# Four graph layers on eight cores: a separate order of the woven steps for each engine

### What is the reference?

```python
h = jnp.maximum(_layernorm(x), 0.0); x = x + L0(h, adj)   # 8-head masked attention, relu, Wo
h = jnp.maximum(_layernorm(x), 0.0); x = x + L1(h, adj)   # 3 layers, below
h = jnp.maximum(_layernorm(x), 0.0); x = x + L2(h, adj)   # dense scores (h W + b) A (h W + b)^T, softmax, elu
h = jnp.maximum(_layernorm(x), 0.0); x = x + L3(h, adj)   # rank-1 scores, softmax, elu

# L1, for each of its 3 layers
scores = si[:, :, None] + sj[:, None, :] + attn_b[l]      # si, sj = x @ attn_w
scores = jnp.where(scores >= 0, scores, 0.2 * scores)
attn = jax.nn.softmax(jnp.where(mask, scores, -jnp.inf), axis=-1)
h = layernorm(x + attn @ x, g1[l], beta1[l])
x = layernorm(h + gelu(h @ W1[l] + b1[l]) @ W2[l] + b2[l], g2[l], beta2[l])
```

### Which lines change?

`ORDER` becomes a dictionary with one order for each of the four engines. All four have 456 steps, and each thread's own steps stay in sequence. A new assertion demands that every bank and buffer is taken by the threads in the same succession on all four engines. What the threads compute, and all waits and tiles, stay as they are.

```diff
--- before.py
+++ after.py
@@ -111,12 +111,30 @@
 
 
 
-ORDER = ("22220220202202022202220202222022220020202022020022210011011011011011011010101000",
-         "10000001000101001010000001001000011101111101111111101011111110001111111001000101",
-         "10100010111010111011010111000000001000100000000000000100001001101111111111101110",
-         "11011111111111010010010001011011000101011011101110011100000000100000010000000000",
-         "10010000010101111111111110111111111111011011011001001000001100000000001101101111",
-         "10110111111111010100001001000101100011111001101011111111")
+ORDER = {"tensor": ("22022222222022200220202022022222002202002022002020020201100011011101100110000000",
+            "10110011010111000001010010001000111011101111001111110111110010111111111100010001",
+            "10101000110100111111010111000000000000000000000011000100001001111101111111110101",
+            "11101101111101011100010001101011101010100111011110110100000000000000000000000110",
+            "01100000101011111111110111011111111101111011110000100001010000000001011111010111",
+            "00111110111110000011001100100111100011101101011111101011"),
+         "vector": ("22202222002022220222000022220002222022222022000222021000100110111001000111101001",
+            "10001001101100100001000101000000011110111101110110110011111111011011111101000101",
+            "01100100011101111001110000000100010000110001000100000010010000110111011011111101",
+            "10001111111111101111001100011011010010011011101101010100000010001000010000001000",
+            "00010100001101101111101111111111110100111111111001000011000100000100000101011111",
+            "11010111111111100100001001010001110011100110011011111111"),
+         "scalar": ("22222200222022220220222222202002200022002022202002000021001101110100100100001111",
+            "01000111101000100101000110110110100110000111110111110101111110011000111100101010",
+            "10110001111111000110000110000000010100101010000000010110100101000110111011111101",
+            "11110111000011101000011101011100110011101111101110000000000100000100010100100000",
+            "00010110110011110111111111001111111111000010011111101000010001000000001111001111",
+            "10110111111110011100001010001001110111001001110101111111"),
+         "gpsimd": ("22222020222222222000220022002220002202222002220022210011110001011001101100011010",
+            "01100000000110110111001001000000111000011100111100111110111011101001011011011101",
+            "01010110010000100100100000001010101001000110110000011001111100110011011010011111",
+            "00111000111111100011110111101010100100100101011011110000001000001110000011101010",
+            "00000001000110111001000011110100110000110111010000001101111101111110111101111101",
+            "11111101110110001001011110111111010010001110001010111101")}
 
 
 def build(nc, x, adj, Wq, Wk, Wv, Wo, attn_w, attn_b, W1, b1, W2, b2, g1, beta1, g2, beta2,
@@ -309,22 +327,29 @@
 
         heads_steps = steps(*["Y"] * ((LAST_STEP - FIRST_WOVEN) // WOVEN))
 
-        threads, done = [thread, thread, heads_steps], [0, 0, 0]
-        order = [int(c) for row in ORDER for c in row]
-        for s in order:
-            after = {0: done[2] > 0, 1: done[2] == len(heads_steps), 2: True}
-            assert after[s]
-            for o in range(len(threads)):
-                k = done[o]
-                if o != s and 0 < k < len(threads[o]):
-                    assert not set(threads[o][k - 1]) & set(threads[o][k]) & set(threads[s][done[s]])
-            done[s] += 1
-        assert done == [len(t) for t in threads]
-
-        def weave(later, heads):
+        def holders(order):
+
+            threads, done, held = [thread, thread, heads_steps], [0, 0, 0], {}
+            for s in order:
+                after = {0: done[2] > 0, 1: done[2] == len(heads_steps), 2: True}
+                assert after[s]
+                for o in range(len(threads)):
+                    k = done[o]
+                    if o != s and 0 < k < len(threads[o]):
+                        assert not set(threads[o][k - 1]) & set(threads[o][k]) & set(threads[s][done[s]])
+                for thing in threads[s][done[s]]:
+                    held.setdefault(thing, []).append((s, done[s]))
+                done[s] += 1
+            assert done == [len(t) for t in threads]
+            return held
+
+        orders = {engine: [int(c) for row in rows for c in row] for engine, rows in ORDER.items()}
+        assert all(holders(order) == holders(orders["tensor"]) for order in orders.values())
+
+        def weave(engine, later, heads):
 
             threads = [later(s) for s in range(STREAMS)] + [heads()]
-            for s in order:
+            for s in orders[engine]:
                 next(threads[s])
             assert all(next(t, None) is None for t in threads)
 
@@ -800,7 +825,7 @@
                     norm(s, 9, X[s])
                     yield from idle(2 + len(turn_steps) + 1 + len(rank1_steps) - 2 + len(tail_steps) + len(elu_steps))
 
-                weave(woven, heads)
+                weave("gpsimd", woven, heads)
 
             @block.tensor
             def _(pe):
@@ -1207,7 +1232,7 @@
                     yield from tail(s, USE_L3)
                     yield from idle(2)
 
-                weave(later, heads)
+                weave("tensor", later, heads)
 
             @block.scalar
             def _(act):
@@ -1463,7 +1488,7 @@
                     yield from tail(s, USE_L3)
                     yield from elu(s, 1)
 
-                weave(later, heads)
+                weave("scalar", later, heads)
 
             @block.vector
             def _(dve):
@@ -1867,7 +1892,7 @@
                     row_tile(NT - 1)
                     yield from elu(joined)
 
-                weave(later, heads)
+                weave("vector", later, heads)
 
 
 _INS = ["x", "adj", "L0_gnn_Wq", "L0_gnn_Wk", "L0_gnn_Wv", "L0_gnn_Wo", "L1_gnn_attn_w", "L1_gnn_attn_b",
```

### Where does the old version spend its time?

How to read it: one execution, slowest core, us unless ns; L and a number is a source line. 1 busy time by engine, 2 the same in 40 slices (tenths; PEclk the granted TensorE clock), 3 DMA queues, 4 the chain that set the end, 5 groups by cost and what they waited for, 6 DMA issues and landing times. The chain is left out here.

```text
span 435.8 us, 7701 instructions; the slowest of 8 cores (433.4 to 435.8 us)
## 1 busy us (share of the span) xinstructions
PE 376.1 (86%) x2674; PEld 241.6 (55%) x2674; DVE 313.1 (72%) x911; ACT 248.7 (57%) x452; POOL 109.2 (25%) x144
## 2 busy tenths in 40 slices
PE   6889998999799189999759999949999998989775
PEld 5433242264237066756647675738766675757664
DVE  5898764726536958487798767699647659879777
ACT  2415446544873383555857554767745535765785
POOL 4330330415200154360415452033120202021100
PEclk9989999999999769999989999997999999999899
DMA  8368879494000035000031200000000000000002
GB/s 218 120 137 219 257 144 236 53 150 138 2 2 2 0 49 146 0 2 2 0 97 12 40 0 2 0 2 0 3 2 0 2 2 1 2 0 2 3 0 98
DMA packets 22662, 23.35 MB, mean 54 GB/s; under 512 B 7120, under 2 KB 18528, under 8 KB 22368
## 3 DMA queue, kind: packets, MB, share of 16 engines
q1 hardware_dynamic: 18288, 19.57, 16.7%
q0 software_dynamic: 4208, 3.28, 5.5%
q10 hardware_dynamic: 128, 0.02, 0.0%
HBM read 22.96 MB, written 3.15 MB: 60 GB/s over the span
## 5 line engine op out<-in xcount | busy, mean ns | idle before, releaser
L1717 DVE TENSOR_TENSOR arena<-g_full,arena 128x512 f16<-128x512 f32 x48 | 33.2, 697 | 46.7 <-ACT g_full L1395 30.4
L1395 ACT ACTIVATE arena<-U,b_col 128x512 f16<-128x512 f32 x48 | 32.9, 686 | 48.3 <-PE U L442 40.5
L423 POOL TENSOR_TENSOR rstd<-ve,minus_half 128x4 f32<-128x4 f32 x20 | 20.9, 1046 | 156.6 <-DVE mean_neg L562 156.5
L1256 ACT ACTIVATE arena<-U 128x512 f32<-128x512 f32 x64 | 35.9, 595 | 31.8 <-PE U L835 31.8
L440 PE MATMUL Y<-weights_hi,arena 128*128 128x256 f16 x192 | 52.4, 273 | 1.8 <-DVE arena L1717 1.8
L442 PE MATMUL Y<-weights_hi,arena 128*128 128x256 f16 x192 | 52.4, 273 | 0.0
L441 PE MATMUL Y<-weights_lo,arena 128*128 128x256 f16 x192 | 52.4, 273 | 0.0
L440 PE MATMUL G<-arena 128*128 128x256 f16 x160 | 45.0, 281 | 2.8 <-DVE arena L1762 1.7
L441 PE MATMUL G<-arena 128*128 128x256 f16 x160 | 44.8, 280 | 0.0
L442 PE MATMUL G<-arena 128*128 128x256 f16 x160 | 44.7, 279 | 0.0
L440 PE MATMUL U<-hT_hi,weights_hi 128*128 128x512 f16 x112 | 43.2, 386 | 0.7 <-DVE hT_lo L1485 0.3
(11 more groups left out here) (272 smaller groups left out, 916.6 us busy)
## 6 DMA issues: line engine op xcount, KB each, us to landing
arena<-in_L_gnn_W SPq DMA_DIRECT2D x5, 1024.0 KB, 6.9
weights_hi<-in_L_gnn_W POOLq DMA_DIRECT2D x6, 512.0 KB, 8.2
qk_parts<-arena SPq DMA_DIRECT2D x8, 256.0 KB, 6.2
arena<-qk_parts SPq DMA_DIRECT2D x12, 128.0 KB, 3.4
x<-in_x SPq DMA_DIRECT2D x2, 512.0 KB, 7.5
z<-in_adj SPq DMA_DIRECT2D x1, 1024.0 KB, 9.9
probs<-in_adj SPq DMA_DIRECT2D x1, 1024.0 KB, 5.0
mask_self<-in_L_gnn_W SPq DMA_DIRECT2D x1, 1024.0 KB, 13.6
```

What stands on the lines that cost most here:

```text
L423: nc.gpsimd.tensor_tensor(rstd[:, s, :], ve[:, s, :], minus_half[:, :], ALU.pow)\
L1256: nc.scalar.activation(PT[:, i % (2 * HG), :], U[i % 2][:, :], ACT.Exp, scale=SCALE)\
L1395: nc.scalar.activation(dst, U[c % 2][:, :], ACT.Gelu, bias=b1_col[:, l, c:c + 1]).then_inc(g_ready[s], 1)
L1717: v.tensor_tensor(GL[:, c % RING, :], G32[:, c % 2, :], GH[:, c % RING, :], ALU.subtract)\
```

### How fast was the old version?

| what | value |
|---|---|
| time, median of 3 runs (lowest, highest) | 436.32 us (436.18, 437.24) |
| the profiled execution's span, slowest of 8 cores | 435.8 us (the others from 433.4) |
| TensorE matmul busy | 376.1 us, 86% |
| VectorE busy | 313.1 us, 72% |
| ScalarE busy | 248.7 us, 57% |
| GpSimd busy | 109.2 us, 25% |
| mean granted TensorE clock, die 0 and die 1 | 0.959 and 0.952 of full speed |

### What did the forecast say?

From about 118 us no engine was full all the time; VectorE's chain set the pace in the holes between feed-forwards. Starting at 436.3 us, minus 7.3 (waits), minus 1.5 (clock), plus 4.0 (new waits) gave 431.5 us, range 424 to 438.5.

### Faster or slower?

Change in run time: -0.38%.

The changed kernel takes 435.59 us (median of 11 runs, 434.55 to 437.22) against 436.78 us for the kernel before on the same chip (11 runs, 436.18 to 440.20). The ratio is 0.9962, with a 95% interval from 0.9945 to 0.9980: 0.4% faster, where 1.1% was forecast (431.5 us, range 424 to 438.5).

What follows compares the result with a forecast made beforehand.

Steps and rivals of the forecast that it cites:

- VectorE sets the pace where two threads change over: From about 118 us, at changes from aggregation to next scores: VectorE's score, statistics and low-part chain paces, TensorE holds still.
- The waits: TensorE's four largest waits, 9.1, 8.2, 6.5 and 5.3 us, all for VectorE, 29.1 us together: a quarter won, 7.3 us.
- the new waits: 4 us set against the gain, since a step moved forward on one engine delays the other thread there.
- The clock: At 150 to 160 us (0.50 of full clock) and 290 to 300 us (0.66), shorter holes shorten slow stretches: 1.5 us won.
- The way to the other side: ScalarE alternates Gelu and exponentials more often; five more 1.28 us table loads that TensorE waits for would give 437.9 us.

### Why the forecast had the direction and not the size

**VectorE sets the pace where two threads change over: right at the second and third changeover.** In a changeover thread 0 goes from its aggregation to its feed-forward while thread 1 computes its next scores: the first at about 140 to 165 us, the second at 208 to 236, the third at 280 to 310. The prediction read this from VectorE being 93 to 97% busy while TensorE worked 30 to 60% of the time. When 1.25 us of VectorE's work (three of four tiles of a layer's closing norm) was left out in each of the second and third changeovers, those stretches shortened by 1.23 and 1.18 us, nearly one for one. The same work left out inside a feed-forward, where TensorE is full, gave nothing (22.75 us with it and without). At the first changeover 3.9 us of the remaining hole are GpSimd's.

**The waits: 7.3 us won against 4 us of new ones, 3.3 us in all. This step failed, and the new waits are the term that was too small.** The prediction took a quarter of TensorE's four largest waits as time won, and set 4 us against it without a row. On the mean of the 8 cores, from the start of the weave on, these four waits fell from 28.6 to 20.1 us, by 8.5 us and more than the quarter. But 7.1 us of other waits came in their place, and all idle time of TensorE fell by 1.4 us only, from 40.7 to 39.3 us. The largest new one is a single wait of 6.4 us for GpSimd's normed tile at the first changeover, where two holes of 5.3 and 5.0 us had been. In the stretches with the two later changeovers TensorE's idle time didn't fall at all (7.6 us before and 7.9 after, 5.6 and 5.6), and they became 0.1 us shorter each.

**The clock, 1.5 us: it gave about 1.0 us, and not at the first changeover.** TensorE's time at half clock (1.2 GHz) in the weave fell from 32.1 to 25.0 us, and its busy time from 289.9 to 288.9 us, for the same products (means of the 8 cores). At the first changeover it ran at 0.5 of full clock for 11.9 us before and after, and was busy in that slow time for 7.5 us instead of 5.2, because products moved into it. At the second and third changeover and in L3 the half-clock time fell from 6.8 to 5.1, 7.3 to 5.1 and 5.1 to 2.1 us, but the stretches they lie in shortened by 0.1 to 0.35 us only: in the last, TensorE's busy time fell by 1.4 us and its idle time rose by 1.1.

These three measured terms, 8.5 and 1.0 us won and 7.1 us of new waits, make 2.4 us; the traces have 2.3 us as the mean of the cores and 2.2 us as the median.

**The main cause of the small gain** is that a wait taken away by order came back as another wait, because the engine waited for had no free time there, or one thread's own chain stood behind it. Around the second and third changeover VectorE was busy 96 to 98% of 18 us on every core, with the old order and with the new ones, so there was no idle time that an order could have filled. Moving VectorE's low part (the remainder of a rounded tile; taking it frees the bank for TensorE's next scores) ahead of a norm took 1.5 us off the wait for it at the second changeover and no time off the stretch; at the third it took 1.6 us off, but another wait grew from at most 1.1 us to 2.0 to 3.4 us, and it cost 0.95 us. In feed-forwards TensorE is full: 38.2 to 39.1 of 40 us on every core from 165 to 205 us. And at the first changeover the 6.4 us are thread 0's own chain over VectorE and GpSimd: statistics, `pow`, shift and a normed tile that each wait for the one before. That the first hole can't be shorter is read from this chain and not from a run. Also the old order and the four new ones hand every bank and buffer from thread to thread in the same succession (replayed from the strings), so the change could move only what lies between those handovers; whether another succession, or other orders with this one, would win more is open.

With the new orders only up to step 121, and the old one behind, the kernel took 1.0016 of the time before: on the mean of the cores a lead of 1.2 us had shrunk to 0.1 us when the next layer's output was done, some 24 us later.

**The way to the other side, more table loads: they came and cost almost nothing.** Four more loads came (the risk named five), 5.1 us of ScalarE between 158 and 172 us. With Gelu replaced by Relu, so that no loads are left in the weave, the new orders gained 1.1 us in the stretch with the first changeover instead of 0.7 us. In all they gained 0.5% (0.9943 against 0.9994 of the time before) instead of 0.4%, which is within the noise of 0.2% of each ratio. From 165 to 205 us TensorE is full, and ScalarE catches up behind it. The Trainium skill, "ScalarE activation tables: per-element evaluation and per-set limits", section "What a function is on this engine", gives 1283 ns for the load between two functions of different sets; the trace agrees with 1.28 us. That is ScalarE's price; what it costs the kernel depends on who waits.

### What carries over to other kernels?

Before a gain is booked from a wait, look at whether the engine waited for was idle at some point in that stretch. Here VectorE was busy 96 to 98% of it: 1.25 us less work gave 1.2 us, while a better-looking order gave none or lost 0.95 us. Compare the sum of all idle time and all busy time before and after, not the largest waits: here the four largest fell by 8.5 us and the sum by 1.4. A hole that is one thread's dependent chain asks for a shorter chain. An early lead can be lost to the order behind it: the new orders up to step 121 lost nearly all of theirs under the old order, while the new orders behind that step kept 1.0 us in the traces, though the measured time (1.0001 of the time before) doesn't show it.

### What did the hardware show that was not expected?

VectorE and GpSimd took turns. VectorE's subtraction of the Gelu's low part (128x512, f16 from f32 in SBUF) took 669 to 695 ns in both kernels when no instruction of GpSimd overlapped it. In the changed kernel 16 of 48 fell beside a two-tensor instruction of GpSimd over 0.5 us long, and took 812 and 820 ns on the mean (cores 0 and 3), 1147 ns at the longest. The trace shows how the longest came about:

```profile
240.75 0.85 POOL L724 TENSOR_TENSOR weights_lo<-arena,weights_hi 128x256 f16<-128x256 f32 x1
...
241.00 1.15 DVE L1742 TENSOR_TENSOR arena<-g_full,arena 128x512 f16<-128x512 f32 x1
```

VectorE's subtraction started 0.25 us behind GpSimd's and ended 0.55 us after it. In all 97 cases of both profiled executions where it started inside an elementwise subtraction or addition of two tensors on GpSimd, with over 0.16 us of that left, it ended 0.55 to 0.59 us after GpSimd's end, however much was left. It goes both ways: in the changed kernel (cores 0 and 3) GpSimd's subtractions that started inside one of VectorE's ended 0.52 to 0.53 us after VectorE's end where over 0.16 us of it was left, and took 1.06 to 1.21 us, against 0.66 us for the shortest. The Trainium skill, "GPSIMD Engine Reference", section "1. Specifications", says that GpSimd shares its SBUF interfaces with VectorE and contends with VectorE instructions that have two SBUF inputs; these rows agree. Over all 48 the mean rose from 697 and 723 ns (cores 0 and 3) to 735 and 737 ns, as more of them now fall beside GpSimd's weight splits and low parts.
